# Layer 0 of a two-layer graph network kernel: the sums of four blocks taken in rounds beside the next four, and one of six rectified chunks moved from VectorE to ScalarE and GpSimd

## The chip, the cores and the metric

The kernel runs on one core of a Trainium2 chip. The metric is device time in microseconds (us). Before the change the median of three runs is 6655.64 us (6654.76 to 6658.46).

## What is computed

The inputs are 6,250 nodes with 64 features and 206,250 edges sorted by destination. Two layers follow each other, each added to its input after a layer norm and a ReLU. The change touches only layer 0:

```python
e = concat([x[row], x[col]])                    # 128 features of an edge
g1 = lrelu(einsum('ef,hgf->heg', e, gate_w1))   # 4 heads x 64: two chunks of 128
alpha = lrelu(einsum('heg,hog->heo', g1, gate_w2))
a = pos[col] * exp(alpha)
m1 = lrelu(einsum('ef,hgf->heg', e, msg_w1))    # 4 heads x 128: four chunks of 128
beta = lrelu(einsum('heg,hog->heo', m1, msg_w2))
out_h = segment_sum(a / rowsum[row] * beta, row)   # rowsum = segment_sum(a, row)
out = mean over the heads of out_h
```

Here `lrelu(v)` is `v` for positive `v` and `0.2 v` otherwise. Layer 1 is a lighter gated sum over the same edges.

## The kernel before

**Tiling.** The edges are cut into 404 blocks of 512 (NB), four of which make a quad (NQ = 101). The hidden layer of a block has six chunks (NK) of 128 rows by 512 edges, k = 0 to 5: chunks 0 and 1 belong to the gates, 2 to 5 to the messages. Each chunk is written into one of three PSUM banks (NL), and a bank is free again when its chunk has been rectified.

**The engines.** Every engine runs its own copy of a loop over the blocks (`fours`: the first four and the last four blocks written out, the others in a hardware loop of one quad), and inside a block it executes its list strictly in order; semaphores tie the engines together. Most function names in the code appear once per engine. When the indices of the input permit it (the branch taken here), the functions are those ending in `_windows`.

- TensorE, block b: products of chunks 2 and 3 (`first_product_windows`, lines 1568 and 1569), transposes of the gathered rows of block b+1 (`turn_far`, line 1557), transposes of the second message pair of b-1 (`turn_pair`, line 1628), chunk 4, then `gate_product(b)` (line 1602), which reads both rectified gate chunks, `pair_product(b, 0)` (line 1620), chunk 5, chunk 0 of b+1, `turn_gates(b)`, `turn_pair(b, 0)`, chunk 1 of b+1 and `pair_product(b, 1)`. In the first block of every quad `sum_quad` (line 1639) comes at the end: 16 matmuls, four tiles by four blocks, that add the weighted messages of the finished quad into a window of 32 nodes for each block.
- ScalarE writes 0.2 times each chunk (`scale_chunk`, line 813) and each pair of messages (`scale_pair`, line 865), copies transposed rows out of PSUM, and takes the exponential (`exp_alpha`, line 888).
- VectorE takes the maximum of a chunk and its scaled copy (`rectify_chunk_windows`, line 1158), the same of the pairs (`rectify_pair`, line 1163), multiplies weights and messages (`spread_weights`, line 1171, and `weigh_pair`, line 1179), and builds the one-hot matrices (`match_near`, line 1147, and `match_src`, line 1189). `spread_weights(b-1)` stands in VectorE's block b, behind `rectify_chunk_windows(b, 2)`; it is the last reader of the gathered rows of block b-1.
- GpSimd, block b: gathers the rows of block b+3 in four indirect DMAs (line 652), the descriptors of which it writes itself. The four buffers `ends` rotate, so that block b+3 overwrites the rows of b-1: `gather0_windows` waits for `weight_ready >= b`, which is `spread_weights(b-1)`, before the first of the four. In the third and fourth block of a quad it also issues two accumulating DMAs each (`add_rows`, line 665), that add the last quad's four windows to the table in memory, one behind the landing of the other.

```python
# GpSimd, block b (gather0_windows is called for block b+3)
pool.wait_ge(transposed, b - 3)
pool.wait_ge(weight_ready, b - 3)
settle(pool)
gather0_tiles(m, 0)
```

**Around it.** In front of layer 0 stand the projection of the node table and a sort of the edges by source. Behind it come the division by the sums, layer 1 and the final projection.

Of the kernel before, what the change touches and what calls it, by code (L numbers as in the profile page):

```python
# [70 lines left out]
assert COPIES == 2 and NT % CH == 0 and NB >= 12 and ROWS * W0 % (P * 5) == 0  # L71


def gnn(nc, x, src, dst, src_rows, dst_rows, dst_all, edge_attr, edge_weight, node_vec, node_vec1, node_vec1_n2,
        w1, gate_w2, msg_w2, prob_w, score_w, review_w, out):
    ctx = ExitStack()
    with ctx:
# [9 lines left out]
        def dram(name, shape, dt=F32):  # L87
# [87 lines left out]
        terms_quad = [terms0[0][:, :, :], terms0[1][:, :, :],  # L175
                      parts_flat[0][:, 4 * WT + NT * D:4 * WT + NT * D + T * W0].rearrange("p (t w) -> p t w", w=W0),
                      parts_flat[1][:, ZW + NB * T:ZW + NB * T + T * W0].rearrange("p (t w) -> p t w", w=W0)]
        gates_T = parts_flat[1][:, ZW + NB * T + T * W0:ZW + NB * T + T * W0 + 2 * P]
        hot_quad = [equal[0][:, :, :].rearrange("p t e -> p (t e)")[:, m * T * WIN0:(m + 1) * T * WIN0]
                    .rearrange("p (t w) -> p t w", w=WIN0) for m in range(4)]  # L180
# [134 lines left out]
        quad_copied = sem("quad_copied")  # L315
        gates_done = sem("gates_done")
        gates_copied = sem("gates_copied")
        gates_turned = sem("gates_turned")
# [30 lines left out]

        def early(b):  # L350

            return isinstance(b, int) and b < 2

# [234 lines left out]
        def _(pool):  # L588
# [200 lines left out]
        def _(act):  # L789
# [71 lines left out]

            def scale_pair(b, a):
# [28 lines left out]
            def edges0_windows(b, quad, m):  # L891
                j = m % 2
                begun = not (isinstance(b, int) and b == 0)
                if begun:
                    scale_pair(b - 1, 1)
                scale_chunk(b, 2)
                if m == 1 and not first_four(b):
                    copy_quad(quad - 1)
                scale_chunk(b, 3)
                if not is_last(b):  # L900
                    copy_ends(b + 1, 1 - j)
                scale_chunk(b, 4)
                copy_gates(b)
                scale_pair(b, 0)
                scale_chunk(b, 5)
                if not is_last(b):
                    scale_chunk(b + 1, 0)
# [43 lines left out]
            with act.If(fit):  # L951
                zero_sums1(1)
                copy_ends(0, 0)
                scale_chunk(0, 0)
                scale_chunk(0, 1)
                fours(act, edges0_windows)
                scale_pair(NB - 1, 1)
                copy_quad(NQ - 1)
# [60 lines left out]
        def _(dve):  # L1019
# [8 lines left out]
            for m in range(4):  # L1028
                link(nc.vector.memset(terms_quad[m][:, :, W0 - 1:W0], 1.0))
# [121 lines left out]
            def rectify_chunk_windows(b, k):  # L1151
                dve.wait_ge(scaled_ready, NK * b + k + 1)
                if not (isinstance(b, int) and b == 0):
                    if k < 2:
# [11 lines left out]
            def spread_weights(b, quad, m):  # L1166

                dve.wait_ge(exp_ready, b + 1)
                if m == 0:
                    wait(dve, summed, quad)  # L1170
                nc.vector.tensor_tensor(terms_quad[m][:, :, H * D:H * D + H], alpha_exp[:, :, :],
# [3 lines left out]
            def weigh_pair(b, a, m):  # L1175
# [4 lines left out]
                    terms_quad[m][:, :, a * 2 * D:(a + 1) * 2 * D].rearrange("p t (h d) -> p t h d", d=D),  # L1180
                    ps_beta[a][:, :].rearrange("p (t h d) -> p t h d", t=T, d=D),
                    terms_quad[m][:, :, H * D + 2 * a:H * D + 2 * a + 2].unsqueeze(3).broadcast_to([P, T, 2, D]),
                    ALU.mult).then_inc(terms_ready, 1)

            def match_src(b, quad, m):

                if m == 0:
                    wait(dve, summed, quad)
                nc.vector.tensor_tensor(hot_quad[m], columns[:, 0:WIN0].unsqueeze(1).broadcast_to([P, T, WIN0]),
# [3 lines left out]
            def edges0_windows(b, quad, m):  # L1193
                half, j = 2 * quad + m // 2, m % 2
                begun = not (isinstance(b, int) and b == 0)
                before_quad, before_m = quad - (m == 0), (m + 3) % 4
                if begun:
                    rectify_pair(b - 1, 1)
                rectify_chunk_windows(b, 2)
                if begun:  # L1200
                    spread_weights(b - 1, before_quad, before_m)
                    match_src(b - 1, before_quad, before_m)
                    weigh_pair(b - 1, 0, before_m)
# [3 lines left out]
                if begun:  # L1207
                    weigh_pair(b - 1, 1, before_m)
# [10 lines left out]
                if not is_last(b):  # L1219
                    rectify_chunk_windows(b + 1, 1)  # L1220
# [157 lines left out]
            with dve.If(fit):  # L1378
                match_near(0, 0, 0)
                rectify_chunk_windows(0, 0)  # L1380
                rectify_chunk_windows(0, 1)
                fours(dve, edges0_windows)
                rectify_pair(NB - 1, 1)
                spread_weights(NB - 1, NQ - 1, 3)
                match_src(NB - 1, NQ - 1, 3)
                weigh_pair(NB - 1, 0, 3)
                weigh_pair(NB - 1, 1, 3)
# [148 lines left out]
        def _(pe):  # L1536
# [24 lines left out]
            def first_product_windows(b, k, half, j):  # L1561
# [4 lines left out]
                wait(pe, hidden_ready, NK * b + k + 1 - NL)  # L1566
# [28 lines left out]
            def gate_product(b):  # L1595

                pe.wait_ge(hidden_ready, NK * b + 2)
# [17 lines left out]
            def pair_product(b, a):  # L1615

                pe.wait_ge(hidden_ready, NK * b + 2 * a + 4)
# [14 lines left out]
            def sum_quad(b, quad):  # L1632

                pe.wait_ge(terms_ready, 2 * b + 2)
                pe.wait_ge(src_hot_ready, b + 1)
                wait(pe, quad_copied, quad)
                for t in range(T):
                    for m in range(4):
                        last = nc.tensor.matmul(ps_sum[m * WIN0:(m + 1) * WIN0, 0:W0], hot_quad[m][:, t, :].bitcast(F32),  # L1639
                                                terms_quad[m][:, t, :], start=(t == 0), stop=(t == T - 1))  # L1640
                last.then_inc(summed, 1)

            def edges0_windows(b, quad, m):
# [19 lines left out]
                if m == 0 and begun:  # L1663
                    sum_quad(b - 1, quad - 1)
# [67 lines left out]
            with pe.If(fit):  # L1732
# [3 lines left out]
                fours(pe, edges0_windows)  # L1736
                turn_pair(NB - 1, 1)
                sum_quad(NB - 1, NQ - 1)
# [102 lines left out]
```

## Time and profile before

The profiled execution took 6656.1 us, of which the span of the core is 6654.2 us.

| stretch (us of the span) | length | what runs | TensorE clock granted |
|---|---|---|---|
| 0 to 667.6 | 668 | projection, sort, first gathers | mixed |
| 667.6 to 4214.3 | 3547 | layer 0, 404 blocks | 1.00 |
| 4214.3 to 4320 | 106 | last additions, division, second norm | 0.51 |
| 4320 to the end | 2334 | layer 1 and projection | 0.50 |

Over the whole span TensorE is busy 66%, VectorE 72%, ScalarE 40% and GpSimd 57%. A busy time is the union of the records of one engine; the ends of matmuls are modelled, and successive ones overlap, so the distance from start to start says more than their lengths. A granted clock of 1.00 is 2.4 GHz and 0.50 is 1.2 GHz.

### The profile page before, as it was taken

Reading aid. Unit: us, or ns where it says so; the run is one execution under the profiler, and the core shown is the slowest. Engines: PE = TensorE matmul, PEld = TensorE weight load, DVE = VectorE, ACT = ScalarE, POOL = GpSimd, SP = SyncE. Lnnn points to the kernel's source line nnn. Section 1 sums busy time; section 2 is a strip of 40 time slices with the busy share of each in tenths; the row PEclk is TensorE's granted clock in tenths of the full one; section 3 lists DMA queues with packets and bytes.
Section 4 is the critical chain, followed back from the end, with each engine's and each line's share of the span. In section 5 each row is a group of like instructions: output and inputs, shape, how many; then the busy total and the mean of one; then the engine's idle time right before and its main releaser. Section 6 shows DMA issues by size and latency. Waiting matters only on the chain.

```text
span 6654.2 us, 117791 instructions
## 1 busy us (share of the span) xinstructions
PE 4382.8 (66%) x24069; PEld 2598.3 (39%) x24069; DVE 4799.1 (72%) x10127; ACT 2634.2 (40%) x6054; POOL 3779.0 (57%) x3799
## 2 busy tenths in 40 slices
PE   3611999999999999999999999233333333333334
PEld 1211444444444444444444444133333333333333
DVE  6986788888888888888888888755555555555554
ACT  1200666666666666666666666200000000000000
POOL 0100555555555555555555555177777777777774
PEclk9955999999999999999999999655555555555555
DMA  8301333333333333333333333222222222222222
GB/s 237 152 0 33 73 72 72 72 72 72 72 72 72 72 72 72 72 72 72 71 71 72 72 71 72 70 51 50 51 50 51 51 50 51 50 51 51 50 51 59
DMA packets 485530, 452.11 MB, mean 68 GB/s; under 512 B 281672, under 2 KB 372041, under 8 KB 483593
## 3 DMA queue, kind: packets, MB, share of 16 engines
q0 software_dynamic: 137360, 180.87, 16.9%
q1 hardware_dynamic: 321118, 246.02, 13.3%
q10 hardware_dynamic: 27008, 24.74, 1.5%
q8 instruction: 14, 0.23, 0.0%
q14 instruction: 30, 0.25, 0.0%
HBM read 363.66 MB, written 87.55 MB: 68 GB/s over the span
## 4 chain that ended last, share of the span: by engine, by line
PE 27%; DVE 26%; issue 20%; POOL 19%; DMA 3%; ACT 3%; POOLq 1%; DVEq 1%; SPq 0%; ACTq 0%
POOL ends L749 11%; POOL work L749 8%; PE ps_beta L1620 6%; DVE work L1158 6%; PE ps_beta L1628 5%; PE ps_hidden L1568 5%; DVE work L1287 5%; PE ps_hidden L1569 4%; DVE beta L1163 4%; DVE ends_hot L1147 3%; PE ps_sum L1639 3%; DVE terms L1179 2%; ACT scaled L813 2%; DVE parts L1179 2%; PE ps_T L1557 1%
## 5 line engine op out<-in xcount | busy, mean ns | idle before, releaser
L1767 PE MATMUL ps_beta<-work,equal 128*128 128x128 f32 x3232 | 834.1, 440 | 1548.5 <-DVE work L1492 1548.5
L652 POOL DMA_INDIRECT ends<-split_table,src_sb x808 | 775.7, 960 | 1456.0 <-issue 1429.7
L1767 PEld LDWEIGHTS ps_beta<-work,equal 128*128 128x128 f32 x3232 | 719.4, 328 | 1663.4 <-issue 1523.3
L1158 DVE TENSOR_TENSOR work<-work,ps_hidden 128x512 f32<-128x512 f32 x1616 | 1099.7, 680 | 256.6 <-ACT work L813 256.0
L1568 PE MATMUL ps_hidden<-ends_parts,w_high 128*128 128x512 f32 x2424 | 1109.4, 458 | 1.2 <-ACT ends_hot L860 1.2
L813 ACT ACTIVATE work<-ps_hidden 128x512 f32<-128x512 f32 x1616 | 965.0, 597 | 325.1 <-DVE work L1158 316.0
L652 POOL DMA_INDIRECT ends<-split_table,gather_sb x808 | 805.5, 997 | 502.4 <-issue 374.6
L749 POOL DMA_INDIRECT work<-src_table,src_sb x808 | 814.8, 1008 | 336.6 <-issue 239.2
L749 POOL DMA_INDIRECT ends<-src_table,gather_sb x808 | 863.5, 1069 | 245.6 <-issue 245.3
L1620 PE MATMUL ps_beta<-work,msg_w_sb 128*64 128x512 f32 x3232 | 871.6, 617 | 192.8 <-DVE work L1158 192.8
L1569 PE MATMUL ps_hidden<-ends_hot,window 128*128 128x512 f32 x2424 | 958.9, 396 | 0.0
L992 ACT ACTIVATE gates<-dots 128x8 f32<-128x8 f32 x404 | 84.2, 209 | 2113.9 <-DVE dots L1473 2113.9
L1568 PEld LDWEIGHTS ps_hidden<-ends_parts,w_high 128*128 128x128 f32 x2424 | 456.2, 188 | 653.7 <-issue 452.6
L865 ACT ACTIVATE beta_scaled<-ps_beta 128x512 f32<-128x512 f32 x808 | 483.7, 599 | 551.3 <-PE ps_beta L1620 549.6
L1158 DVE TENSOR_TENSOR work<-scaled,ps_hidden 128x512 f32<-128x512 f32 x808 | 554.1, 686 | 186.3 <-ACT scaled L813 186.3
L1163 DVE TENSOR_TENSOR beta<-beta_scaled,ps_beta 128x512 f32<-128x512 f32 x808 | 554.4, 686 | 116.1 <-ACT beta_scaled L865 116.1
L813 ACT ACTIVATE scaled<-ps_hidden 128x512 f32<-128x512 f32 x808 | 484.3, 599 | 223.0 <-PE ps_hidden L1569 195.4
L1628 PE MATMUL ps_beta<-ident,beta 128*128 128x128 f32 x3232 | 524.6, 285 | 55.3 <-DVE beta L1163 31.4
L1486 DVE TENSOR_TENSOR work<-ends,gates 128x256 f32<-128x256 f32 x202 | 88.7, 439 | 589.4 <-DMA ends<-src_table,gather_sb 589.4
L1569 PEld LDWEIGHTS ps_hidden<-ends_hot,window 128*128 128x128 f32 x2424 | 460.2, 190 | 36.6
L1628 PEld LDWEIGHTS ps_beta<-ident,beta 128*128 128x128 f32 x3232 | 343.2, 140 | 190.1 <-DVE beta L1163 171.2
L665 POOL DMA_DIRECT2D sums<-key_rows x404 | 382.1, 946 | 42.6 <-ACT key_rows L872 22.4
(156 smaller groups left out, 6189.6 us busy)
## 6 DMA issues: line engine op xcount, KB each, us to landing
window<-window_table SPq DMA_DIRECT2D x808, 96.2 KB
dst_rows_sb<-by_src SPq DMA_DIRECT2D x404, 128.0 KB
window_table<-parts SPq DMA_DIRECT2D x50, 770.0 KB, 3.3
ends<-in_edge_attr SPq DMA_DIRECT2D x202, 128.0 KB
key_rows<-in_edge_attr SPq DMA_DIRECT2D x202, 128.0 KB
sums<-key_rows POOLq DMA_DIRECT2D x404, 32.6 KB
sums<-parts ACTq DMA_DIRECT2D x10, 1305.0 KB, 14.9
ends<-split_table,src_sb POOLq DMA_INDIRECT x808
```

The lines of the kernel that those rows point to most:

```text
L652: pool.indirect_dma_start(out=ends[m][:, t, :], out_offset=None, in_=split_table, in_offset=bass.IndirectOffsetOnAxis(ap=src_windows[m][:, ...
L665: pool.dma_start(sums0[0][bass.ds(first, WIN0), :], quad_sum[m * WIN0:(m + 1) * WIN0, :], accum_op=ALU.add).then_inc(quad_added, 16)
L749: pool.indirect_dma_start(out=ends1_windows[m][:, t, :], out_offset=None, in_=src_table, in_offset=bass.IndirectOffsetOnAxis(ap=src_window ...
L813: nc.scalar.activation(scaled[k % NL][:, :], ps_hidden[k % NL][:, :], ACT.Copy, scale=SLOPE).then_inc(scaled_ready, 1)
L865: nc.scalar.activation(beta_scaled[:, a * B:(a + 1) * B], ps_beta[a][:, :], ACT.Copy, scale=SLOPE).then_inc(beta_scaled_ready, 1)
L1158: nc.vector.tensor_tensor(hidden[k][:, :], scaled[k % NL][:, :], ps_hidden[k % NL][:, :], ALU.max).then_inc(hidden_ready, 1)
L1163: nc.vector.tensor_tensor(beta_T[a], beta_scaled[:, a * B:(a + 1) * B], ps_beta[a][:, :], ALU.max).then_inc(beta_ready, 1)
L1568: nc.tensor.matmul(o, w1_high[:, k * P:(k + 1) * P], ends_parts[j][:, :], start=True, stop=False)
L1569: nc.tensor.matmul(o, window[j][:, k * P:(k + 1) * P], ends_hot[j][:, :], start=False, stop=True).then_inc(hidden_done, 1)
L1620: last = nc.tensor.matmul(ps_beta[a][i * D:(i + 1) * D, :], msg_w2_sb[:, 2 * a + i, :], hidden[2 + 2 * a + i][:, :], start=True, stop=True)
L1628: last = nc.tensor.transpose(ps_beta[a][:, t * P:(t + 1) * P], beta_T[a][:, t * P:(t + 1) * P], ident[:, :])
L1767: last = nc.tensor.matmul(ps_beta[0][0:WIN, 0:W1], hot[m % 2][:, t, :].bitcast(F32), terms1_windows[m][:, t, :], start=(m == 0 and t == 0) ...
```

## The change

It does two things. First, the 16 matmuls of a quad's sums no longer stand in one piece. A second set of four buffers for the weighted messages (`terms_quads[1]`) and for the one-hot matrices (`hot_quads[1]`) lets the next quad be written meanwhile, and each of the next four blocks ends with one round of four matmuls (`sum_round`). The copy out of PSUM and the four accumulating DMAs follow one quad later (`copy_quad(quad - 2)`, `add_rows(quad - 2, ...)`), and the loops are written over two quads (`quads`) where buffers alternate.

Second, chunk 1 (the second gate chunk) is rectified without VectorE: ScalarE writes `0.2 v` and `relu(0.8 v)` (`raise_chunk`), and GpSimd adds the two into `hidden[1]` (`rectify_second`), a new instruction of 128 partitions by 512 elements. `gate_product(b)` then waits for `added_ready >= b + 1`. The bank of chunk 1 is free once ScalarE has read it twice.

The core of the diff (semaphores, views and the numbering of waits by `rectified` are left out):

```diff
             def edges0_windows(b, quad, m):          # GpSimd
                 more = not (isinstance(b, int) and b >= NB - 3)
-                adds = m >= 2 and not first_four(b)
+                adds = m >= 2 and not first_two(quad)
                 if more:
                     gather0_windows(b + 3, quad + (m + 3) // 4, (m + 3) % 4)
                 if adds:
-                    add_rows(quad - 1, 2 * m - 4)
+                    add_rows(quad - 2, 2 * m - 4)
                 if more:
                     gather0_tiles((m + 3) % 4, T // 2)
+                rectify_second(b)
                 if adds:
-                    add_rows(quad - 1, 2 * m - 3)
+                    add_rows(quad - 2, 2 * m - 3)
...
+            def rectify_second(b):
+
+                pool.wait_ge(raised_ready, 2 * b + 2)
+                wait(pool, gates_done, b)
+                nc.gpsimd.tensor_tensor(hidden[1][:, :], raised, sloped, ALU.add).then_inc(added_ready, 1)
...
-                fours(pool, edges0_windows)
-                for m in range(4):
-                    add_rows(NQ - 1, m)
+                fours_late(pool, edges0_windows)
+                for quad in range(NQ - 2, NQ):
+                    for m in range(4):
+                        add_rows(quad, m)
...
+            def raise_chunk(b):                      # ScalarE
+
+                act.wait_ge(hidden_done, NK * b + 2)
+                wait(act, added_ready, b)
+                nc.scalar.activation(sloped, ps_hidden[1][:, :], ACT.Copy, scale=SLOPE).then_inc(raised_ready, 1)
+                nc.scalar.activation(raised, ps_hidden[1][:, :], ACT.Relu, scale=1.0 - SLOPE).then_inc(raised_ready, 1)
...
                 scale_alpha(b)
                 if not is_last(b):
-                    scale_chunk(b + 1, 1)
+                    raise_chunk(b + 1)
                 exp_alpha(b)
...
                                         ALU.max).then_inc(alpha_ready, 1)
-                if not is_last(b):
-                    rectify_chunk_windows(b + 1, 1)
...
             def gate_product(b):                     # TensorE
 
-                pe.wait_ge(hidden_ready, NK * b + 2)
+                pe.wait_ge(hidden_ready, rectified(b, 0))
+                pe.wait_ge(added_ready, b + 1)
                 wait(pe, gates_copied, b)
...
-            def sum_quad(b, quad):
+            def sum_round(b, quad, t, odd):
 
-                pe.wait_ge(terms_ready, 2 * b + 2)
-                pe.wait_ge(src_hot_ready, b + 1)
-                wait(pe, quad_copied, quad)
-                for t in range(T):
-                    for m in range(4):
+                if t == 0:
+                    pe.wait_ge(terms_ready, 2 * b + 2)
+                    pe.wait_ge(src_hot_ready, b + 1)
+                    wait(pe, quad_copied, quad)
+                for m in range(4):
...
                 pair_product(b, 1)
-                if m == 0 and begun:
-                    sum_quad(b - 1, quad - 1)
+                if not first_four(b):
+                    sum_round(b - 1 - m, quad - 1, m, 1 - odd)
```

## Rows read from the trace of the kernel before

**Rows 1.** Busy time by stretch: start:end, length, each engine, clock, DMA share, GB/s.

```profile
667.60:4214.30 3546.70, 3296.60 (x20200) 1736.56 (x20200) 2962.03 (x5655) 2441.11 (x5353) 1948.20 (x2011) 1.00 0.33 71
...
2501.35:2536.38 35.03, 32.60 (x204) 17.18 (x208) 29.34 (x57) 24.16 (x53) 19.39 (x20) 1.00 0.34 71
...
2511.43:2519.62 8.19, 7.67 (x43) 4.06 (x43) 7.29 (x15) 5.98 (x13) 4.39 (x5) 1.00 0.36 72
...
2527.95:2538.28 10.33, 9.68 (x76) 5.00 (x75) 8.48 (x16) 6.62 (x14) 5.35 (x6) 1.00 0.39 85
```

**Rows 2.** The chain that ended last, one quad: start, us, what.

```profile
2501.35 1.90 PE ps_sum L1639 x32
...
2518.15 0.23 PE ps_hidden L1568
...
2518.61 1.01 PE ps_beta L1620 x4
```

**Rows 3.** Timeline of one block: start, us, engine and line [idle before, releaser].

```profile
2513.37 0.17 DVE L1171 TENSOR_TENSOR terms<-alpha_exp,ends 128x16 f32<-128x16 f32 x1
...
2513.90 0.64 PE L1602 MATMUL ps_alpha<-work,gate_w_sb 128*32 128x256 f32 x8
...
2514.32 0.94 POOL L652 DMA_INDIRECT ends<-split_table,src_sb  x1 [3.50 <-issue]
...
2514.99 1.08 PE L1620 MATMUL ps_beta<-work,msg_w_sb 128*64 128x512 f32 x4 [0.45 <-DVE work L1158]
...
2518.73 0.60 ACT L813 ACTIVATE work<-ps_hidden 128x512 f32<-128x512 f32 x1 [0.73 <-DVE work L1158]
...
2519.10 0.97 POOL L652 DMA_INDIRECT ends<-split_table,src_sb  x1 [0.30 <-DMA sums<-key_rows]
...
2519.36 0.69 DVE L1158 TENSOR_TENSOR work<-work,ps_hidden 128x512 f32<-128x512 f32 x1 [0.58 <-ACT work L813]
...
2521.56 0.17 DVE L1171 TENSOR_TENSOR parts<-alpha_exp,ends 128x16 f32<-128x16 f32 x1
```

**Rows 4.** GpSimd's timeline: first and last gather of three other blocks of a quad.

```profile
2495.94 1.06 POOL L652 DMA_INDIRECT ends<-split_table,gather_sb  x1 [0.83 <-DVE parts L1171]
...
2499.84 0.95 POOL L652 DMA_INDIRECT ends<-split_table,gather_sb  x1 [0.31 <-issue]
2506.12 0.94 POOL L652 DMA_INDIRECT ends<-split_table,src_sb  x1 [5.33 <-issue]
...
2509.86 0.95 POOL L652 DMA_INDIRECT ends<-split_table,src_sb  x1 [0.30 <-issue]
...
2522.55 1.05 POOL L652 DMA_INDIRECT ends<-split_table,gather_sb  x1 [1.56 <-issue]
...
2527.46 0.97 POOL L652 DMA_INDIRECT ends<-split_table,gather_sb  x1 [0.30 <-issue]
```

**Rows 5.** Groups of GpSimd instructions: forms, count, busy us, mean ns, idle before.

```profile
L596 POOL COPY before<-spare 128x128 f32<-128x128 f32 x1 | 0.3, 283 | 0.0
...
L1835 POOL MEMSET const-float32-1.0<- 128x1 f32 x1 | 0.1, 102 | 0.0
```

**Rows 6.** Busy time and clock by stretch, around layer 0's end and start.

```profile
4214.00:4215.00 1.00, 0.30 (x8) 0.00 (x0) 0.00 (x0) 0.39 (x1) 0.00 (x0) 1.00 0.03 8
...
4216.00:4217.00 1.00, 0.00 (x0) 0.00 (x0) 0.00 (x0) 0.00 (x0) 0.33 (x1) 0.94 0.19 11
...
673.00:674.00 1.00, 1.00 (x5) 0.71 (x4) 0.83 (x2) 0.67 (x2) 0.70 (x2) 0.57 0.17 31
```

**Rows 7.** Timeline of TensorE at layer 0's start, four matmuls apart.

```profile
669.86 0.79 PE L1568 MATMUL ps_hidden<-ends_parts,w_high 128*128 128x512 f32 x1 [1.16 <-ACT ends_hot L860]
...
671.73 0.63 PE L1568 MATMUL ps_hidden<-ends_parts,w_high 128*128 128x512 f32 x1
```

**Rows 8.** GpSimd's timeline: the last quad's accumulating DMAs, first and last.

```profile
4215.57 0.76 POOL L665 DMA_DIRECT2D sums<-key_rows  x1 [17.54 <-ACT key_rows L872]
...
4226.29 0.76 POOL L665 DMA_DIRECT2D sums<-key_rows  x1 [2.12 <-DMA sums<-key_rows]
```

More of the change, by code:

```diff
@@ L348, in fours, with quads, fours_late, rectified @@
                 body(NB - 4 + m, NB // 4 - 1, m)
+        def quads(eng, body):
+            for quad in range(3):
+                for m in range(4):
+                    body(4 * quad + m, quad, m, quad % 2)
+            with eng.Fori(1, (NQ - 3) // 2) as i:
+                for odd in (1, 0):
+                    for m in range(4):
+                        body(8 * i + 8 - 4 * odd + m, 2 * i + 2 - odd, m, odd)
+            for quad in range(NQ - 2, NQ):
+                for m in range(4):
+                    body(4 * quad + m, quad, m, quad % 2)
+        def fours_late(eng, body):
+            for b in range(8):
+                body(b, b // 4, b % 4)
+            with eng.Fori(2, NQ - 1) as i:
+                for m in range(4):
+                    body(4 * i + m, i, m)
+            for m in range(4):
+                body(NB - 4 + m, NQ - 1, m)
         def early(b):
             return isinstance(b, int) and b < 2
+        NV = NK - 1
+        def rectified(b, k):
+            return NV * b + (0 if k == 0 else k - 1) + 1
+        def drained(eng, b, k):
+            if k == 4:
+                wait(eng, raised_ready, 2 * b + 2)
+            elif k >= NL:
+                wait(eng, hidden_ready, rectified(b, k - NL))
+            else:
+                wait(eng, hidden_ready, rectified(b - 1, k + NL))
+        def first_two(quad):
+            return isinstance(quad, int) and quad < 2
         def first_four(b):
@@ L1378, in _ @@
             with dve.If(fit):
+                dve.wait_ge(row_out[0], 16 * ((NT + 1) // 2))
+                dve.wait_ge(row_out[1], 16 * (NT // 2))
+                dve.wait_ge(tables_split, 32)
+                for m in range(4):
+                    nc.vector.memset(terms_quads[1][m][:, :, W0 - 1:W0], 1.0).then_inc(ones_set, 1)
                 match_near(0, 0, 0)
                 rectify_chunk_windows(0, 0)
-                rectify_chunk_windows(0, 1)
-                fours(dve, edges0_windows)
+                quads(dve, edges0_windows)
                 rectify_pair(NB - 1, 1)
[L1384 to L1387, printed above, removed]
+                spread_weights(NB - 1, NQ - 1, 3, 0)
+                match_src(NB - 1, NQ - 1, 3, 0)
+                weigh_pair(NB - 1, 0, 3, 0)
+                weigh_pair(NB - 1, 1, 3, 0)
             with dve.Else():
@@ L1630, in turn_pair, with edges0_windows @@
                 last.then_inc(beta_turned, 1)
-            def sum_quad(b, quad):
-                pe.wait_ge(terms_ready, 2 * b + 2)
-                pe.wait_ge(src_hot_ready, b + 1)
-                wait(pe, quad_copied, quad)
-                for t in range(T):
-                    for m in range(4):
[L1639 to L1643, printed above, removed]
+            def sum_round(b, quad, t, odd):
[3 more added lines that the diff above has]
+                    wait(pe, quad_copied, quad)
+                for m in range(4):
+                    last = nc.tensor.matmul(ps_sum[m * WIN0:(m + 1) * WIN0, 0:W0], hot_quads[odd][m][:, t, :].bitcast(F32),
+                                            terms_quads[odd][m][:, t, :], start=(t == 0), stop=(t == T - 1))
+                if t == T - 1:
+                    last.then_inc(summed, 1)
+            def edges0_windows(b, quad, m, odd):
                 half, j = 2 * quad + m // 2, m % 2
@@ L1735, in _ @@
                 first_product_windows(0, 1, 0, 0)
-                fours(pe, edges0_windows)
+                pe.wait_ge(ones_set, 4)
+                quads(pe, edges0_windows)
                 turn_pair(NB - 1, 1)
-                sum_quad(NB - 1, NQ - 1)
+                for t in range(T):
+                    sum_round(NB - 1, NQ - 1, t, 0)
             with pe.Else():
```

88 lines of the change are left out of this document (54 added, 34 removed).

## The prediction

> **What bounds the kernel now.** I read the busy time by stretch first. Layer 0 is 3546.7 us of the span, TensorE has 3296.6 us of records in it and VectorE 2962, and the granted clock is 1.00 throughout [rows 1]. A quad takes 35.03 us there. Three of its blocks take about 8.2 us each (one is shown), and the block with the quad's sums takes 10.33 us [rows 1]. So 404 blocks at 35.03 / 4 = 8.76 us are the 3540 us of the stage.
>
> The chain of waits comes second. In the quad's long block it holds the 16 sums as one piece of 1.90 us [rows 2], and elsewhere it goes from TensorE to ScalarE to VectorE and back. No engine is full in an ordinary block: TensorE waits 0.45 us for VectorE ahead of the pair product, VectorE 0.58 us for ScalarE ahead of the very maximum that the change takes from it, and ScalarE 0.73 us ahead of that chunk's scaling [rows 3]. That is what the change can collect.
>
> The third view is the timeline of one block, read for GpSimd. Its first gather starts 0.95 us after VectorE's `spread_weights` (2514.32 against 2513.37) [rows 3], after an idle time of 3.50 us; the block at 2506.12 was idle for 5.33 us before it [rows 4]. The code says which wait this is: the buffer's last reader, `weight_ready >= b`. The profile puts most of these to "issue", but names L1171 in the case of 2495.94 [rows 4]. In the same block `gate_product` starts at 2513.90, only 0.53 us after `spread_weights`, and before GpSimd has even begun its gathers [rows 3].
>
> **What the change removes.** The 1.90 us piece becomes four rounds of 1.90 / 4 = 0.475 us. VectorE loses one maximum of 0.69 us per block and the wait of 0.58 us before it [rows 3]. On the clean side this would be worth a few hundred us; the first rival below works it out.
>
> **What it adds on ScalarE.** One scaling of 0.60 us [rows 3] becomes two instructions of that size. They stand ahead of `exp_alpha` and of the next `scale_pair`. In the block shown, chunk 1's product is done near 2518.7 and the second pair's near 2519.6, so the two end near 2519.9, and `exp_alpha` and `scale_pair` before 2520.8. That is when the round on TensorE lets chunk 2's scaling begin. I cost it at nothing; without the round as cover it would be 0.5 us per block.
>
> **What it adds on GpSimd, and the order of it.** This is the term that decides. `rectify_second(b)` stands in GpSimd's block b behind all four gathers of block b+3, and these wait for `spread_weights(b-1)`. TensorE's `gate_product(b)` waits for its sum. Before, the gate product came 0.53 us after `spread_weights(b-1)`. Now between the two lie:
> - 0.95 us from `spread_weights` to the first gather [rows 3].
> - The four gathers. First start to last end: 4.85 us (2495.94 to 2499.84 + 0.95), 4.69 us (2506.12 to 2509.86 + 0.95), 5.88 us (2522.55 to 2527.46 + 0.97) [rows 4], and 5.75 us (2514.32 to 2519.10 + 0.97) [rows 3]. The latter two hold one `add_rows`, which stays ahead of the sum. The mean is 5.29 us.
> - 0.30 us until the next GpSimd instruction starts, the idle time between the gathers [rows 4].
> - The sum itself, 128x512 from two operands. No such row exists. A copy of 128x128 took 283 ns and a memset of one column 102 ns [rows 5]. That is 0.18 us for 128 columns, so 0.10 + 4 x 0.18 = 0.83 us if two operands cost as one, and 0.10 + 8 x 0.18 = 1.55 us if each is read in turn. I take the middle, 1.2 us. VectorE is out of work at that moment, so no clash of the two is added.
> - 0.05 us for the release of TensorE.
>
> Together 0.95 + 5.29 + 0.30 + 1.2 + 0.05 = 7.8 us.
>
> The Trainium skill, page "GPSIMD Engine Reference", section "Elementwise — side-by-side cycle accounting", gives 4497 ns for such an add over 2048 columns, and speaks against moving elementwise work there. An estimate by that page is 1.12 us for 512 columns, which would take some 30 us off the total and change nothing else.
>
> From the gate product to the next `spread_weights` the way is a loop, since the exponential that `spread_weights(b)` reads comes from `gate_product(b)`, and VectorE executes ahead of it the pair's maximum and chunk 2's. By rows it is 2521.56 - 2513.90 = 7.66 us [rows 3]. The 0.45 us of waiting ahead of the pair product goes, because VectorE has long finished by then, and a round of 0.475 us is added: 7.7 us. The block thus takes 7.7 + 7.8 = 15.5 us in place of 8.76, at the clock of before. The second `add_rows` of a block runs beside the 7.7 us and costs nothing.
>
> **The clock.** TensorE would work some 8 us of the 15.5 and then stand still for about 7. Behind layer 0 the last matmul ended at 4214.3, and the clock was at 0.94 in the stretch from 4216 to 4217, which puts the fall near 4216.9, after 2.6 us without matmuls [rows 6]. An idle time of 7 us should therefore end at half speed in nearly every block. At the start of layer 0 the products began at 669.86 [rows 7], and the stretch from 673 to 674 has 0.57, a rise near 673.86, 4.0 us later [rows 6]. At the low level four matmuls took 671.73 - 669.86 = 1.87 us, 0.47 each [rows 7], against 0.23 [rows 2]. So each block begins with 4.0 us at half pace, in which TensorE gets 2.0 us behind. The bounds are nothing (the clock never falls) and a loop in which all of TensorE's part is doubled. That part is the gates (0.5 us), two pair products (1.01 us each), two chunks (0.47 us each), four transposes (0.4 us) and a round (0.475 us), together 4.4 us. I take 2.0 us, as the rows of the rise say: 17.5 us per block.
>
> **The ends.** The last three blocks gather nothing, so the price counts for 401 blocks. The copy and the accumulating DMAs of two quads in place of one now follow the end of the loop, each behind the landing of the one before. Four took 4215.57 to 4226.29 and one more step, about 13 us [rows 8], so 13 us are added. The four memsets and the waits ahead of the loop are under 2 us.
>
> **The sum.** 401 x (17.5 - 8.76) = 3505 us, plus 13 us, on the profiled execution's 6656.1 us gives 10174 us. The median of the runs is 0.5 us lower; I say 10170 us.
>
> **Rivals.**
> 1. Faster: the gathers are not in the way. If the idle time before them were caused by something that the slower loop lets come early, so that GpSimd is through with them when `raise_chunk` is done, the block would be as long as the loop alone. Four times 7.7 us is 30.8 us per quad, (35.03 - 30.8) x 101 = 427 us less, and with the 13 us the time is 6242 us. It decides where GpSimd's 5.29 + 0.30 + 1.2 us could end by the end of chunk 4's product. For it speaks that the profile names "issue" for most of those idle times. Against it speak the code's order, and that the start follows `spread_weights` by 0.94 to 0.99 us in the blocks shown. Chance 0.04.
> 2. The queue is as I say, but the clock stays up: 401 x (15.5 - 8.76) + 13 = 2716 us more, 9372 us. It needs the idle time to be judged otherwise than behind layer 0. The clock stayed at 1.00 over waits of 0.5 us [rows 3], which says little about 7 us. Chance 0.13.
> 3. The clock stays down for whole blocks: 15.5 + 4.4 = 19.9 us, 401 x 11.14 + 13 = 4480 us more, 11136 us. For it speaks that TensorE's work in a burst is broken by its wait for the first pair. Against it, the rise at layer 0's start came in a stretch that was no denser. Chance 0.11. The Trainium skill, page "TensorE: Matmul & The Clock Gate", section "Part 4: PE-mode transpose", says that transposes do not count as busy for the gate. A burst here holds 14 of them; no row before separates them from other matmuls, and the rule would favour this rival.
> 4. The forecast as summed: chance 0.72.
>
> That the new wait does nothing, because the sum is in time anyway, is rival 1.
>
> **The numbers.** Rivals 1 and 3 are left out of the range, 0.15 together. Its lower end is rival 2, 9350 us. Above, the unknown sum on GpSimd adds 0.35 x 401 = 140 us, and a clock that rises later than 4 us may add most of the way to rival 3: 11000 us. A difference of 0.2% is about what the measurement can tell from none. Faster by more than that: 0.04. Within it: 0, since no case ends there. Slower: 0.96, the other three.
>
> **What the changed profile would show.** In layer 0 GpSimd's new instruction would start 0.3 us behind the fourth gather, TensorE's longest wait would stand ahead of the gate product, about 7 us in each of 400 blocks, and the distance of gate products would be 16 to 19 us, longer in the third and fourth block of a quad. Layer 1 would be unchanged. The granted clock in layer 0 would be between 0.6 and 0.85. I am wrong if a gate product starts less than 5 us after the `spread_weights` of the block before, if the adds take over 1.6 us, or if the clock stands at 1.00 or 0.50 through the stage.

## The result and the profile after

The changed kernel takes 10069.2 us (median of 4 runs) against 6655.9 us: 1.513 times as long, 95% interval 1.510 to 1.515. The forecast was 10170 us. The profiled execution took 10070.0 us, with a span of 10068.4 us.

The busy time by stretch shows where the time went, from GpSimd's first sum to its last (columns as in [rows 1], which it answers):

```profile
676.20:7574.80 6898.60, 3987.89 (x20104) 1964.66 (x20104) 2756.27 (x5230) 2601.78 (x5737) 2439.92 (x2399) 0.79 0.16 37
...
4007.62:4025.25 17.63, 9.79 (x51) 4.82 (x51) 6.91 (x13) 6.34 (x14) 7.12 (x8) 0.79 0.19 38
```

Between the first and the last of 404 sums lie 6898.6 us, so a block takes 6898.6 / 403 = 17.12 us where it took 8.76. The granted clock was 1.00 and is 0.79. No engine is busy for more than 9.79 of 17.63 us in the block shown (from one gate product to the next).

The waits by who waited for whom, from 3000 to 5000 us (engine, line, what ended the wait: total us, times, longest), hold the new one:

```profile
POOL ends L699 <- issue: 1274.7, 413, 12.1
DVE beta L1237 <- ACT beta_scaled L938: 1074.2, 234, 9.7
...
ACT parts L950 <- PE ps_alpha L1680: 870.6, 116, 9.3
PE ps_alpha L1680 <- issue: 843.0, 116, 9.0
```

L1680 is the gate product. TensorE waits 843.0 / 116 = 7.3 us ahead of it in every block. ScalarE waits for its result and VectorE for the pair behind it. The profile names "issue" and not GpSimd, as it did for GpSimd's own wait in [rows 4]; the code and the next rows say who it is. L699 is the gather.

The timeline of one block answers to [rows 3]:

```profile
4007.62 1.08 PE L1680 MATMUL ps_alpha<-work,gate_w_sb 128*32 128x256 f32 x8 [7.66 <-issue]
...
4016.96 0.17 DVE L1245 TENSOR_TENSOR parts<-alpha_exp,ends 128x16 f32<-128x16 f32 x1
4017.97 1.06 POOL L699 DMA_INDIRECT ends<-split_table,gather_sb  x1 [9.61 <-issue]
...
4020.28 0.95 POOL L712 DMA_DIRECT2D sums<-key_rows  x1
...
4022.88 0.97 POOL L699 DMA_INDIRECT ends<-split_table,gather_sb  x1 [0.30 <-issue]
4023.86 1.29 POOL L719 TENSOR_TENSOR work<-parts 128x512 f32<-128x512 f32 x1
...
4025.25 1.08 PE L1680 MATMUL ps_alpha<-work,gate_w_sb 128*32 128x256 f32 x8 [7.84 <-issue]
```

It reads as a ring. `spread_weights` at 4016.96 lets the gathers begin 1.01 us later, four gathers and an accumulating DMA (L712) take until 4023.85, the sum until 4025.15, and the gate product starts 0.10 us after it. From there it is 9.3 us to the next `spread_weights`.

The clock falls and rises once per block. Here are the stretches of that block, with the clock in the column before the last two:

```profile
4007.62:4011.00 3.38, 3.38 (x13) 0.96 (x14) 0.00 (x0) 0.73 (x2) 0.74 (x1) 0.50 0.11 10
4011.00:4012.00 1.00, 1.00 (x4) 0.75 (x4) 0.69 (x1) 0.38 (x2) 0.00 (x0) 0.67 0.00 0
4012.00:4017.41 5.41, 5.41 (x36) 3.08 (x33) 3.10 (x8) 4.39 (x11) 0.00 (x0) 1.00 0.21 61
4017.41:4021.00 3.59, 0.00 (x0) 0.00 (x0) 3.12 (x5) 0.84 (x2) 2.73 (x3) 1.00 0.12 20
4021.00:4022.00 1.00, 0.00 (x0) 0.00 (x0) 0.00 (x0) 0.00 (x0) 0.70 (x2) 0.95 0.71 70
4022.00:4025.00 3.00, 0.00 (x0) 0.00 (x0) 0.00 (x0) 0.00 (x0) 2.70 (x3) 0.50 0.26 52
```

TensorE starts at the 1.2 GHz level (0.50), rises near 4011.7 (0.67 in the slice from 4011 to 4012), which is 4.0 us later, and falls near 4021.9 (0.95 in the slice from 4021 to 4022), 4.5 us after its last matmul ended at 4017.41. That nearly every block begins like this shows in the gate product's matmuls over the whole run (ns min/median/max, first and last start), most of which take the length of the low level; before, none took over 404 ns:

```profile
L1680 PE MATMUL ps_alpha<-work,gate_w_sb x3232: 379/634/637, 677.6 to 7577.4; 128*32 128x256 f32 x191
```

### The profile page after: what moved, and what is told of

The parts are those of the page before. It is cut to its first block, busy times and chain, and to the rows that moved or that the text cites. A ratio compares the mean times of both kernels' runs of the same rounds, so it can differ in the third digit from the quotient of the medians.

```text
span 10068.4 us, 117323 instructions
## 1 busy us (share of the span) xinstructions
PE 5089.8 (51%) x24069; PEld 2835.0 (28%) x24069; DVE 4603.8 (46%) x9727; ACT 2805.1 (28%) x6458; POOL 4308.9 (43%) x4203
## 4 chain that ended last, share of the span: by engine, by line
PE 33%; issue 32%; DVE 15%; POOL 14%; ACT 3%; DMA 2%; DVEq 1%; POOLq 1%; SPq 0%; ACTq 0%
PE ps_beta L1698 12%; POOL ends L804 7%; PE ps_hidden L1645 7%; POOL work L804 6%; PE ps_hidden L1646 5%; PE ps_alpha L1680 4%; DVE work L1360 4%; DVE work L1232 4%; ACT scaled L925 2%; PE ps_sum L1717 2%; DVE parts L1253 2%; DVE ends_hot L1221 2%; PE ps_beta L1706 2%; PE ps_alpha L1689 1%; DVE terms L1253 1%
## 5 line engine op out<-in xcount | busy, mean ns | idle before, releaser
L699 POOL DMA_INDIRECT ends<-split_table,src_sb x808 | 780.5, 966 | 2712.3 <-issue 2643.2
L1680 PE MATMUL ps_alpha<-work,gate_w_sb 128*32 128x256 f32 x3232 | 435.3, 629 | 2913.8 <-issue 2906.6
L699 POOL DMA_INDIRECT ends<-split_table,gather_sb x808 | 807.6, 999 | 2116.0 <-issue 2047.0
L1645 PE MATMUL ps_hidden<-ends_parts,w_high 128*128 128x512 f32 x2424 | 1273.3, 525 | 1.2 <-ACT ends_hot L915 1.2
L1698 PE MATMUL ps_beta<-work,msg_w_sb 128*64 128x512 f32 x3232 | 1231.8, 852 | 2.0 <-DVE work L1232 2.0
L1646 PE MATMUL ps_hidden<-ends_hot,window 128*128 128x512 f32 x2424 | 1058.6, 437 | 0.0
L804 POOL DMA_INDIRECT work<-src_table,src_sb x808 | 853.1, 1056 | 336.7 <-issue 245.9
L950 ACT ACTIVATE parts<-ps_alpha 128x256 f32<-128x256 f32 x404 | 155.2, 384 | 3010.5 <-PE ps_alpha L1680 3010.5
L1680 PEld LDWEIGHTS ps_alpha<-work,gate_w_sb 128*32 128x32 f32 x3232 | 92.5, 139 | 3078.4 <-issue 3077.6
L1232 DVE TENSOR_TENSOR work<-work,ps_hidden 128x512 f32<-128x512 f32 x1212 | 821.9, 678 | 24.6 <-ACT work L925 14.1
L1232 DVE TENSOR_TENSOR work<-scaled,ps_hidden 128x512 f32<-128x512 f32 x808 | 555.1, 687 | 411.9 <-ACT scaled L925 411.9
L925 ACT ACTIVATE work<-ps_hidden 128x512 f32<-128x512 f32 x1212 | 723.7, 597 | 31.8 <-PE ps_hidden L1646 29.7
L1646 PEld LDWEIGHTS ps_hidden<-ends_hot,window 128*128 128x128 f32 x2424 | 553.4, 228 | 51.9
L719 POOL TENSOR_TENSOR work<-parts 128x512 f32<-128x512 f32 x404 | 519.8, 1287 | 21.3 <-ACT parts L933 17.6
```

The source lines that it names most:

```text
L699: pool.indirect_dma_start(out=ends[m][:, t, :], out_offset=None, in_=split_table, in_offset=bass.IndirectOffsetOnAxis(ap=src_windows[m][:, ...
L719: nc.gpsimd.tensor_tensor(hidden[1][:, :], raised, sloped, ALU.add).then_inc(added_ready, 1)
L804: pool.indirect_dma_start(out=ends1_windows[m][:, t, :], out_offset=None, in_=src_table, in_offset=bass.IndirectOffsetOnAxis(ap=src_window ...
L925: nc.scalar.activation(scaled[k % NL][:, :], ps_hidden[k % NL][:, :], ACT.Copy, scale=SLOPE).then_inc(scaled_ready, 1)
L1232: nc.vector.tensor_tensor(hidden[k][:, :], scaled[k % NL][:, :], ps_hidden[k % NL][:, :], ALU.max).then_inc(hidden_ready, 1)
L1645: nc.tensor.matmul(o, w1_high[:, k * P:(k + 1) * P], ends_parts[j][:, :], start=True, stop=False)
```

## The experiments

The theory is the order of GpSimd's queue: the sum stands behind four gathers that cannot start before `spread_weights` of the block before, and TensorE stands behind the sum. The rivals are the sum's own price, and the rounds or the second set of buffers.

### Each half alone

In `rounds_only` chunk 1 goes back to ScalarE and VectorE:

```diff
-                rectify_second(b)
...
-                    raise_chunk(b + 1)
+                    scale_chunk_windows(b + 1, 1)
...
+                if not is_last(b):
+                    rectify_chunk_windows(b + 1, 1)
```

> The first half of the change alone: the sums in rounds with two sets of buffers, chunk 1 scaled and rectified as before by ScalarE and VectorE. Theory: this half has no part in the loss. If every round of 0.475 us lies on the loop of its block, a block takes 8.19 + 0.475 = 8.67 us and the total is 6656 - 404 x 0.09 + 13 = 6630 us; if the rounds fit into TensorE's waits it is 8.2 us per block and 6440 us. I expect 6440 to 6640. Rival (rounds or buffers cost the time): about 10000 us.

Measured: 6745.7 us, 1.0132 times before (1.0115 to 1.0149). The theory that this half has no part in the loss of 3413 us holds, but my range was missed: rounds alone cost 89 us. The chain of waits of that kernel says why (start, us, what):

```profile
2504.05 1.01 PE ps_beta L1695 x4
2505.06 0.58 PE ps_sum L1714 x8
2505.64 0.43 PE ps_hidden L1643
...
2512.82 1.01 PE ps_beta L1695 x4
2513.83 0.58 PE ps_sum L1714 x8
```

Every block now has its round in the chain, 0.58 us each, and the block shown takes 8.77 us. Four of those are 35.1 us, which is what the quad took before with its one piece [rows 1]: four times 0.58 us is even 0.4 us more than the piece of 1.90 us. On top of it ScalarE's copy out of PSUM now waits for the last accumulating DMA to land (the timeline of ScalarE):

```profile
2526.52 0.39 ACT L940 ACTIVATE key_rows<-ps_sum 128x261 f32<-128x261 f32 x1 [1.82 <-DMA sums<-key_rows]
```

In `chunk_only` the other half stands on the kernel before, in the order of the change:

```diff
                     gather0_tiles((m + 3) % 4, T // 2)
+                rectify_second(b)
...
-                    scale_chunk(b + 1, 1)
+                    raise_chunk(b + 1)
...
-                    rectify_chunk_windows(b + 1, 1)
```

> The second half of the change alone: chunk 1 by ScalarE and GpSimd, in the order of the changed kernel, and the sums of a quad in one piece as before. Theory: the whole loss is here. The piece of 1.9 us per quad replaces four rounds of 0.475 us, so the total stays within 100 us of the changed kernel's 10069 us. Rival (rounds or buffers cost the time): 6700 us or less.

Measured: 10001.0 us, 1.502 times before (1.4998 to 1.5048), 68 us less than the changed kernel. Nearly the whole loss is here: 3344 us over that run's own 6657.0 us before.

### The same change with the sum ahead of the gathers

```diff
             def edges0_windows(b, quad, m):          # GpSimd
+                rectify_second(b)
                 if more:
                     gather0_windows(b + 3, quad + (m + 3) // 4, (m + 3) % 4)
...
-                rectify_second(b)
```

> The changed kernel with one line moved: GpSimd's sum of chunk 1 stands ahead of the four gathers of its block instead of behind them. Theory (order of GpSimd's queue): the 5.3 us of gathers and the wait for the buffer's last reader are no longer ahead of the gate product, so the block falls from 17.2 us to the loop of 7.7 us or a little over: 6240 to 6450 us, and the granted clock in layer 0 is 1.00 again. Rival (the sum on GpSimd is dear by itself, 1.29 us, or clashes with VectorE): the sum stays on the way, a block takes at least 8.76 + 1.3 us: 7180 us or more. Rival (the rounds or the second set of buffers cost the time): nothing changes, about 10070 us.

Measured: 6827.1 us, 1.0256 times before (1.0239 to 1.0273). One line moved takes away 3242 of the 3413 us. The granted clock of the whole span goes from 0.719 to 0.795, and in layer 0 it is 1.00 again:

```profile
2000.00:4000.00 2000.00, 1796.86 (x10933) 930.17 (x10929) 1487.97 (x2843) 1386.63 (x3117) 1355.76 (x1315) 1.00 0.31 69
```

The rival of the rounds falls. The rival of the sum's own price falls as the cause of the 3413 us: the time is far under its 7180 us. But the time stays 171 us above before, where I expected 6240 to 6450 us, so something smaller was missed.

> The second half alone with the sum ahead of the gathers. Theory: VectorE loses one maximum and a wait, together up to 1.2 us of an ordinary block of 8.19 us, and the quad's piece of 1.9 us stays: 4 x 7.3 + 2.1 to 4 x 7.8 + 2.1 us per quad, that is 31.3 to 33.3 us against 35.03, and 6280 to 6480 us. Rival (the sum on GpSimd is dear by itself): over 7180 us.

Measured: 6847.7 us, 1.0288 times before. My range, 6280 to 6480 us, was missed, and the time is not over the 7180 us of the rival either. The timeline of this kernel shows something that I had not priced:

```profile
2505.22 0.95 POOL L684 DMA_DIRECT2D sums<-key_rows  x1
...
2505.82 1.67 POOL L691 TENSOR_TENSOR work<-parts 128x512 f32<-128x512 f32 x1
...
2506.64 0.90 DVE L1215 TENSOR_TENSOR parts<-alpha_exp,ends 128x16 f32<-128x16 f32 x1
...
2507.59 0.64 PE L1644 MATMUL ps_alpha<-work,gate_w_sb 128*32 128x256 f32 x8 [0.50 <-issue]
```

L1215 is `spread_weights`, 128x16 elements, 0.17 us in [rows 3]. Beside GpSimd's sum it takes 0.90 us, and it ends 0.05 us after the sum. The sum itself stands behind an accumulating DMA (L684) in GpSimd's queue. Its record of 1.67 us in place of 1.29 begins 0.35 us before that DMA's ends; the last section shows that `spread_weights` is not what makes it long. In this block the gate product starts 0.1 us after the sum.

### Dose: half of the queue, and twice the sum

```diff
                     gather0_windows(b + 3, quad + (m + 3) // 4, (m + 3) % 4)
+                rectify_second(b)
                 if adds:
                     add_rows(quad - 2, 2 * m - 4)
                 if more:
                     gather0_tiles((m + 3) % 4, T // 2)
-                rectify_second(b)
```

> The changed kernel with GpSimd's sum between the second and the third gather, so that two gathers stay ahead of it and two gathers and the accumulating DMA do not. Theory (the length of GpSimd's queue ahead of the sum is the price): a block loses two gathers of 1.25 to 1.35 us and, in every second block, 0.95 us, in the mean 3.1 us. 10069 - 3.1 x 401 = 8830 us; if the idle time of TensorE, then some 4.6 us, no longer brings the clock down in every block, up to 600 us less: 8230 to 8850 us. Rival (what counts is the wait for the buffer's last reader alone, not what follows it): about 10069 us.

Measured: 8740.0 us, 1329 us or 3.3 us per block less than the changed kernel, inside the expected range. The rival falls: the price goes by the length of what is ahead of the sum, and not by the wait for the last reader alone. The granted clock is 0.86 from 3000 to 5000 us, where the changed kernel has 0.80, so it still falls between the bursts, and how much of the 3.3 us is clock was not told apart.

```diff
+                nc.gpsimd.tensor_tensor(spare_add, raised, sloped, ALU.add)
                 nc.gpsimd.tensor_tensor(hidden[1][:, :], raised, sloped, ALU.add).then_inc(added_ready, 1)
```

> The changed kernel with a second sum of the same size, into a spare tile, ahead of GpSimd's own. Theory: the sum lies in full on the way that ends every block, 1.29 us by the profile: 10069 + 404 x 1.29 = 10590 us, a little more if TensorE's longer idle time costs clock. Rival (the sum is hidden beside other work): no change, under 10100 us.

Measured: 10630.7 us against 10590 us expected, 562 us more than the changed kernel or 1.39 us per block. The sum is on the way in full.

### The clock's share

```diff
             def gate_product(b):
+                wait(pe, gates_copied, b)
+                for _ in range(28):
+                    nc.tensor.matmul(ps_alpha[:, 0:2 * P], ident[:, :], w1_far[:, 0:2 * P], start=True, stop=True)
                 pe.wait_ge(hidden_ready, rectified(b, 0))
                 pe.wait_ge(added_ready, b + 1)
-                wait(pe, gates_copied, b)
```

> The changed kernel with 28 matmuls of 128x256 per block that nobody reads, in TensorE's idle time ahead of the gate product (into columns that the gate product overwrites). They should take about 6 us of the 7.7 us. Theory (each block begins at half clock because of that idle time): the granted clock in layer 0 is 1.00 and a block falls from 17.2 us to 15.5 us: 10069 - 1.7 x 404 = 9380 us. Rival (the half clock of the first 4 us lies beside other waits): no change, about 10069 us. If the matmuls outlast the idle time, the total is over both.

Measured: 11457.4 us. The 28 matmuls took twice what I had reckoned and outlasted the idle time, so this run does not tell what the clock costs. Timeline:

```profile
4001.76 12.25 PE L1676 MATMUL ps_alpha<-w_far,ident 128*128 128x256 f32 x56
```

The same with 14:

> The kernel with idle matmuls again, with 14 in place of 28. In the run before, 28 took 12.25 us (56 records of 0.218 us at full clock) and outlasted the idle time of 7.7 us; 14 should take 6.1 us. Theory (each block of the changed kernel begins at half clock because of TensorE's idle time): the granted clock in layer 0 is 1.00 and a block falls from 17.2 us to 15.5 us: 10069 - 1.7 x 404 = 9380 us. Rival (the half clock lies beside other waits): no change, about 10069 us.

Measured: 9507.8 us, granted clock 0.99 from 668 to 7000 us, a gain of 561 us or 1.4 us per block over the changed kernel. I expected 9380 us, a gain of 1.7 us per block. TensorE's timeline and GpSimd's at the end of the idle time:

```profile
4001.79 6.20 PE L1676 MATMUL ps_alpha<-w_far,ident 128*128 128x256 f32 x28
...
4008.89 0.64 PE L1682 MATMUL ps_alpha<-work,gate_w_sb 128*32 128x256 f32 x8 [0.90 <-POOL work L719]
```

With the idle time short, the profile names the wait's true end: `POOL work L719`, GpSimd's sum. From this gate product to the next `spread_weights` (4016.77) it is 7.88 us at full clock, against 9.34 us in the changed kernel.

### A version that beats both

The rounds were left as what could be saved. First their accumulating DMAs one block earlier (`adds = m in (1, 2)`):

> Rounds alone, with the four accumulating DMAs of a quad in the second and third block of the next but one quad instead of the third and fourth. Theory: the rounds-only kernel loses twice, 0.58 us of round in the chain of every block (which costs what the piece of 1.9 us cost before), and the copy out of PSUM that waits for the last accumulating DMA to land (56.9 us in 56 quads of its trace, 1.0 us each). Only the second goes here: 6746 - 101 = 6645 us. Rival (that wait is covered): 6746 us.

Measured: 6721.9 us, 24 us less than `rounds_only`. The wait of ScalarE for the DMA is gone from the waits of this kernel, but it had held TensorE up by less than its length. Missed by 77 us.

Then each round moved into the time in which TensorE waits for VectorE:

```diff
                 gate_product(b)
+                if m >= 1 and not first_four(b):
+                    sum_round(b - 1 - m, quad - 1, m - 1, 1 - odd)
+                if m == 0 and not first_two(quad):
+                    sum_round(b - 5, quad - 2, 3, odd)
                 pair_product(b, 0)
...
                 pair_product(b, 1)
-                if not first_four(b):
-                    sum_round(b - 1 - m, quad - 1, m, 1 - odd)
```

> Rounds alone, DMAs earlier as in the run before, and each round between the gate product and the pair product instead of at the block's end: there TensorE waits 0.5 us for VectorE in every block (the four rounds of a quad then run in its second, third and fourth following block and the next quad's first, and ScalarE's copy stands behind scale_alpha). Theory (the round at the block's end stands in the chain from the second pair to chunk 2, the one in TensorE's waiting time does not): a block takes 8.2 to 8.3 us and the total is 6656 - 101 x (35.03 - 33.0) + 13 = 6460 us. Rival (TensorE is full, so a round costs its 0.5 us wherever it stands): about 6650 us.

Measured: 6494.1 us, 0.9753 times before (0.9740 to 0.9766). It beats both kernels. The forecast was 6460 us, and the rival of about 6650 us falls. Its chain of waits, the second pair product of five blocks in a row:

```profile
2504.25 1.01 PE ps_beta L1695 x4
2505.26 0.43 PE ps_hidden L1643
...
2512.45 1.01 PE ps_beta L1695 x4
...
2520.64 1.01 PE ps_beta L1695 x4
...
2528.99 1.01 PE ps_beta L1695 x4
...
2537.34 1.01 PE ps_beta L1695 x4
```

A quad takes 2537.34 - 2504.25 = 33.09 us, and no `ps_sum` stands behind the pair product any more. Four ordinary blocks of before are 4 x 8.19 = 32.8 us [rows 1], so in this place the 1.9 us of sums cost about 0.3 us per quad, and at the block's end all of it.

Last, chunk 1 on ScalarE and GpSimd, with the sum ahead of the gathers, in this version:

> As the run before, and chunk 1 by ScalarE and GpSimd with the sum ahead of the gathers. Theory: what VectorE saves (a maximum of 0.6 us and the wait before it) is spent by ScalarE's second instruction ahead of the exponential and the pair, and by VectorE's spread_weights, which reads two operands from SBUF and lasted up to 1.6 us beside GpSimd's sum in place of 0.17 us. So it is no faster than the run before, 6460 to 6700 us. Rival (the saved maximum counts once nothing else is late): 6250 to 6400 us.

Measured: 6676.9 us, 1.0024 times before (1.0014 to 1.0034), 183 us more than without it and inside the range of 6460 to 6700 us. Which of the two suspects it is, the last run tells:

```diff
                     scale_chunk_windows(b + 1, 1)
+                    nc.scalar.activation(raised, w1_far[:, 0:B], ACT.Relu, scale=1.0 - SLOPE)
```

> The rounds_hidden kernel (6494 us) with one more ScalarE instruction of 128x512 per block, from a constant into a spare tile, where the changed kernel has its second one for chunk 1: ahead of the exponential and of the second pair's scaling. GpSimd and VectorE keep their work. It separates the two suspects behind hidden_add_first's 6677 us. Theory (ScalarE's place is the price): its 0.5 us lie on the way of every block, 6494 + 404 x 0.5 = 6700 us, or somewhat less where TensorE is late anyway. Rival (the price is GpSimd's sum beside VectorE's two-operand instructions, and ScalarE has room): 6494 to 6530 us.

Measured: 6506.9 us, 13 us more, which is at the edge of what can be told (0.9769 times before, 0.9756 to 0.9782, against 0.9740 to 0.9766 for `rounds_hidden`). My theory falls and the rival holds: ScalarE has room. (The extra instruction reads a constant and not the bank of chunk 1, so what a longer hold on the bank costs is not in it.) That leaves the sum's move to GpSimd as the likely cause of the 183 us. The timeline of `hidden_add_first`, where an accumulating DMA (L712) stands just ahead of the sum:

```profile
3028.42 0.59 ACT L933 ACTIVATE parts<-ps_hidden 128x512 f32<-128x512 f32 x1
3029.35 0.94 POOL L712 DMA_DIRECT2D sums<-key_rows  x1
3029.95 1.68 POOL L719 TENSOR_TENSOR work<-parts 128x512 f32<-128x512 f32 x1
3030.91 0.75 DVE L1245 TENSOR_TENSOR parts<-alpha_exp,ends 128x16 f32<-128x16 f32 x1
3031.69 0.19 PEld L1680 LDWEIGHTS ps_alpha<-work,gate_w_sb 128*32 128x32 f32 x8 [0.62 <-issue]
```

ScalarE's part is ready at 3029.0, GpSimd is still issuing DMAs, the sum begins at 3029.95 and ends at 3031.63, and the gate product follows at 3031.7. `spread_weights` takes 0.75 us and ends with the sum. So even ahead of the gathers the sum still has the DMAs of the block before ahead of it. The two sums before this one have only gathers just ahead of them, and they are in time:

```profile
3012.23 1.29 POOL L719 TENSOR_TENSOR work<-parts 128x512 f32<-128x512 f32 x1 [0.44 <-ACT parts L933]
...
3020.74 1.29 POOL L719 TENSOR_TENSOR work<-parts 128x512 f32<-128x512 f32 x1 [0.83 <-ACT parts L933]
```

GpSimd waits for ScalarE there, and the gate products start at 3014.60 and 3023.08, 1.1 us after the sums end. From 3014.60 to the gate product four blocks on (3049.50) a quad takes 34.90 us, against 33.39 us in `rounds_hidden` (3015.23 to 3048.62). How these 1.5 us divide between GpSimd's queue and the clash with `spread_weights` was not tried apart.

## Why the prediction was right

Its steps, each against what the runs showed:

- **The order of GpSimd's queue decides.** Shown by `both_add_first` (3242 of 3413 us gone with one line) and by `add_halfway` (3.3 us per block against 3.1 reckoned).
- **The queue, 7.8 us.** In four consecutive blocks `spread_weights` to gate product is 8.12, 8.29, 7.25 and 7.06 us, mean 7.7. Inside it the sum took 1.29 us for my 1.2, and the 0.30 us in front of the sum did not occur (it starts where the gather ends). The estimate of 1.12 us by the Trainium skill, page "GPSIMD Engine Reference", section "Elementwise — side-by-side cycle accounting", was low too.
- **The loop, 7.7 us.** 7.88 us at full clock in the block shown.
- **The clock, 2.0 us.** The sign and the mechanism were right, the size is the term that was off: 1.4 us by `kept_busy_14`. The rise came 4.0 us after the start, as taken. What was wrong is that all of the 2.0 us would be on the way. Up to the end of the pair product TensorE loses 1.3 us (4007.62 to 4010.53 against 4008.89 to 4010.47). The rest of the slow stretch, chunk 5 and part of chunk 0, runs beside ScalarE's and VectorE's work on the pair. 0.6 us x 401 = 240 us too much.
- **The fall of the clock** came 4.5 us after the last matmul here, and not 2.6 us as behind layer 0. In idle times of 7 us both give the same.
- **ScalarE's second instruction, nothing.** `act_extra` shows 13 us, about 0.03 us per block, in another version of the kernel. In the changed kernel itself it was not tried.
- **No clash with VectorE.** True in the changed kernel, where `spread_weights` takes 167 to 173 ns in all 404 blocks. It is false once the sum is moved ahead of the gathers.
- **The ends, 13 us.** The last two quads' DMAs, eight in a row, start from 7584.79 to 7607.11, against four from 4215.57 to 4226.29 [rows 8]: 11.6 us more.
- **Layer 1, unchanged.** Not quite. From the last of these DMAs to the end it is 2461.3 us, before 2427.9 us, so 33 us were added behind layer 0. One group of layer 1's gathers takes 1056 ns in the mean in place of 1008 ns, 808 times, though its code did not change. Why is open.

Together: 7.7 + 7.88 + 1.4 = 17.0 us per block, measured 17.12 where I had 17.5. That is 152 us too high in layer 0: the clock's 240 us, less what the loop had too little. The 33 us of layer 1, which no term of mine held, went the other way, so that the total of 101 us too high looks a little better than the terms are.

Rival 1 was priced too kindly. With the queue out of the way the change would not give 6242 us but 6827 us. Of the 171 us over before, `rounds_only` shows 89 for the rounds; the rest goes with the sum on GpSimd, which is late behind accumulating DMAs and holds `spread_weights` up, in shares that were not measured. No form of the change with chunk 1 on GpSimd that was run was faster than before. Rivals 2 and 3 fall with the clock of 0.79 in layer 0. What transposes do to the clock is not tested by this: the first of the burst starts at 4012.08 (L1689), after the rise.

## What to carry to other kernels

Before work goes to an engine that has idle time, ask what stands ahead of it in that engine's queue, and what that waits for: an engine that was only 57% busy added 8.4 us to each block, because the new instruction stood behind a wait that came late in the block, and most of the idle time was that wait. A piece of work that is split to fill gaps gains only where the pieces stand in the gaps: the same four rounds cost 89 us at the block's end and, with their DMAs earlier, gained 166 us in the place where TensorE waits anyway. A new idle time on TensorE can be paid a second time in its clock: 7 us of it cost 1.4 us more per block here.

## What the runs showed of the hardware

- **`spread_weights` on VectorE, with both operands in SBUF, waits for the end of GpSimd's sum.** In the three timelines in which the two overlap it ends 0.03 to 0.05 us after the sum, whenever it started. The group of `spread_weights` in `chunk_add_first` (columns: duration in ns min/median/max, first and last start) against 167 to 174 ns before:

```profile
L1215 DVE TENSOR_TENSOR terms<-alpha_exp,ends x110: 167/169/173, 2002.7 to 3999.2; 128x16 f32<-128x16 f32 x110
L1215 DVE TENSOR_TENSOR parts<-alpha_exp,ends x108: 170/763/1646, 2019.4 to 3979.8; 128x16 f32<-128x16 f32 x108
```

  In the blocks where the sum falls on it, it lasts up to 1.65 us. The Trainium skill, page "GPSIMD Engine Reference", section "Specifications", names this contention for VectorE instructions with two SBUF inputs, and the trace agrees: both operands of `spread_weights` come from SBUF. The maxima, which have one operand in PSUM, keep their length beside the sum (L1232 in `hidden_add_first`: 670 to 692 ns in all 2020). The sum does not pay for it. In `both_add_first` `spread_weights` starts only 0.13 us before the sum's end, and the sum's record is as long as with 0.85 us of overlap above:

```profile
2042.30 0.94 POOL L712 DMA_DIRECT2D sums<-key_rows  x1
...
2042.89 1.67 POOL L719 TENSOR_TENSOR work<-parts 128x512 f32<-128x512 f32 x1
...
2044.43 0.18 DVE L1245 TENSOR_TENSOR parts<-alpha_exp,ends 128x16 f32<-128x16 f32 x1
```

  The long records of the sum, 1.6 to 1.7 us, are those that begin behind an accumulating DMA, some 0.35 us before the DMA's record ends. Behind a gather it is 1.29 us.
- **A plain fp32 matmul of 128x256 takes 0.435 us at 2.4 GHz** (28 from 4001.76 to the gate product's start at 4013.94 in `kept_busy`), in two records.
- **The clock fell 2.6 us after the last matmul in one place and 4.5 us after it in another.** In the first, behind layer 0 of the kernel before [rows 6], TensorE had already stood still twice shortly before its last matmuls, for 1.42 us up to 4210.84 and for 0.83 us up to 4212.33; in the second, in the changed kernel, it had been busy. A single fall does not tell how long a wait may be.
